# Two transformer layers on eight cores: an earlier query tile, two later waits, and a softmax division spread over three engines

## The edit

Group 0's second query tile goes from the split parts straight into the stack, issued by SyncE part by part, and no longer through memory (its store to memory stays, for the other groups). The last two jobs use other buffers. The list of early events holds all first-half pieces of group 0 ahead of group 1's, and two fewer of group 1's; START falls from 3 to 2. The last SHIFT comes a step later, and the first "LESS" (the subtraction of the high part) two steps after its turn, not one. In the division, ScalarE copies the turned sums to SBUF, VectorE takes the reciprocals there and frees the bank, and GpSimd does the two products. The division of the last group's halves stays on VectorE.

```diff
 def buffer_of(job):
-    return 2 if job == len(JOBS) - 1 else job % 2
+    return {len(JOBS) - 2: 2, len(JOBS) - 1: 0}.get(job, job % 2)
...
 def attention_plan():
-    ahead = [("S", u, n) for u in range(2) for n in range(HG)] + [("S", 0, n) for n in range(HG, len(PIECES) - 1)]
-    ahead += [("S", 1, HG), ("S", 0, len(PIECES) - 1), ("S", 1, HG + 1), ("SHIFT", 0)]
+    ahead = [("S", 0, n) for n in range(SECOND)]
+    ahead += [("S", 1, 0), ("S", 1, 1), ("S", 0, 8), ("S", 0, 9), ("S", 0, 10), ("S", 1, 2), ("S", 0, 11), ("S", 1, 3), ("SHIFT", 0)]
...
-        while given < min(len(queue), rate * (x + 1)) and x >= (queue[given][1] - FIRST + 1) * T + 2:
+        while given < min(len(queue), rate * (x + 1)) and x >= (queue[given][1] - FIRST + 1) * T + 2 \
+                and (queue[given] != ("SHIFT", GROUPS - 1) or x >= PROJECT_AT[0] - 1):
             plan.append(queue[given])
             given += 1
         for i in range(NQT):
             if x == PROJECT_AT[i]:
                 assert given == len(queue)
                 plan.append(("TURN", i))
-            elif x == PROJECT_AT[i] + 1:
+            elif x == PROJECT_AT[i] + NQT - i:
                 plan.append(("LESS", i))
...
-EARLY, START = HG + len(PIECES) + 3, 3
+EARLY, START = HG + len(PIECES) + 1, 2
...
+        def last_queries(eng, n, done):
+            for k, blocks in enumerate(((0, 3, 5), (1, 4), (2,))):
+                eng.wait_ge(S[("hi_r", "mid_r", "low_r")[k]], n + 1)
+                for b in blocks:
+                    eng.dma_start(q_stk[0][b * HD:(b + 1) * HD, :, P:QS], part[buffer_of(n)][0:GF, 0, place(n, k), :]).then_inc(done, 16)
...
             for n in range(len(JOBS)):
-                if n == JOBS.index((5, "k")):
+                if n == JOBS.index((4, "q")):
+                    last_queries(sp, n, tile1_in[0])
+                elif n == JOBS.index((5, "k")):
...
             written(pool, q4)
-            for u in range(2):
-                load_queries(g, u, P, QS, tile1_in[u])
+            load_queries(g, 1, P, QS, tile1_in[1])
...
@@ GpSimd's program @@
+            def divide(u):
+                pool.wait_ge(S["s_read"], S_AT[("OUT", u)] + 1)
+                for i in range(NQT):
+                    last = g.tensor_tensor(on[:, i, u * HG:(u + 1) * HG, :], out_s[:, i, :, 0:HD],
+                                           rsum[:, i, :].unsqueeze(2).broadcast_to([P, HG, HD]), ALU.mult)
+                last.then_inc(S["on_r"], 1)
...
             project_v(T - 1, {1: lambda: sub_job(k6, 1), 2: piece, 3: lambda: spread_all(0), 5: piece, 7: lambda: turn_job(k7), 9: piece})
-            piece()
             sub_job(k7, 0)
             spread_keys(1, 0)
-            piece()
+            early_pieces(2)
             sub_job(k7, 1)
             spread_keys(1, 1)
             piece()
             spread_keys(1, 2)
-            early_pieces(3)
+            piece()
             spread_all(2)
...
@@ ScalarE's program @@
+            def copy_out(u):
+                k = S_AT[("OUT", u)]
+                act.wait_ge(S["s_full"], k + 1)
+                after(act, S["on_r"], u)
+                sc.copy(out_s[:, :, :, :].rearrange("p i h w -> p (i h w)"), ps[:, s_bank(k), 0:QS]).then_inc(S["oc_r"], 1)
...
@@ VectorE's program @@
             def divide(u):
...
-                src = ps[:, s_bank(k), 0:QS].rearrange("p (i h w) -> p i h w", i=NQT, h=HG)
-                v.reciprocal(rsum[:, :, :], src[:, :, :, HD]).then_inc(S["rs_r"], 1)
-                dve.wait_ge(S["rs_r"], u + 1)
-                for i in range(NQT):
-                    last = v.tensor_tensor(on[:, i, u * HG:(u + 1) * HG, :], src[:, i, :, 0:HD],
-                                           rsum[:, i, :].unsqueeze(2).broadcast_to([P, HG, HD]), ALU.mult)
-                last.then_inc(S["s_read"], 1)
+                dve.wait_ge(S["oc_r"], u + 1)
+                after(dve, S["on_r"], u)
+                v.reciprocal(rsum[:, :, :], out_s[:, :, :, HD]).then_inc(S["s_read"], 1)
```

More of the change, by code:

```diff
@@ L179 @@
 SPREADS = ((0, len(JOBS) - 3, 4), (0, len(JOBS) - 1, 4), (1, len(JOBS) - 2, 6), (1, len(JOBS) - 1, 7))
-EARLY_AT = (0, 2 * HG, EARLY - 1 - 2 * HG)
+EARLY_AT = (0, SECOND, EARLY - 1 - SECOND)
 def build(nc, x_d, wq0_d, w0r_d, biases_d, wff_d, lb0_d, wq_d, wk_d, wv_d, wo_d, w1m_d, lb1_d,
@@ L243, in build @@
         rsum = sb("rsum", [P, NQT, HG])
+        out_s = sb("out_s", [P, NQT, HG, OW])
         with ExitStack() as later:
@@ L313, in build @@
             k_full v_full q_full v_r turned_r rope_r roped_r kt_full hi_r hi_sub mid_r mid_sub low_r m_full m_r
-            spread_r stk_full stk_r rows_r ngm_r lgp_r eg_r eqm_r rank_r gsum_r grec_r gate_r mid1_r
-            ones_r pads_r pads_in s_full s_read pm_r nh_r nl_r x_full x_read sel_r pv_done po_r rs_r
+            spread_r stk_full stk_r rows_r ngm_r lgp_r eg_r eqm_r rank_r grec_r gate_r mid1_r
+            ones_r oc_r on_r pads_r pads_in s_full s_read pm_r nh_r nl_r x_full x_read sel_r pv_done po_r rs_r
             tc_full onh_r tc_sub onl_r mct_r y_full y_r y_out""".split()
@@ L566, in _ @@
                 load_queries(g, u, P, QS, tile1_in[u])
+            def divide(u):
[4 more added lines that the diff above has]
+                last.then_inc(S["on_r"], 1)
             for e in PLAN:
+                if e[0] == "OUT":
+                    divide(e[1])
                 if e[0] != "X":
@@ L778, in score_piece @@
                 elif u < FIRST and n == HG:
-                    pe.wait_ge(tile1_in[u], 16 * NPARTS)
+                    pe.wait_ge(tile1_in[u], 16 * (NPARTS if u else NT))
                 elif u < FIRST and n == SECOND:
@@ L884, in turn_done @@
                 if i == NQT:
+                    pe.wait_ge(S["on_r"], GROUPS - 1)
                     te.transpose(s_free(("TURN", i))[:, 0:P], on[:, 0].rearrange("p h d -> p (h d)")[:, DONE_C * P:], ident[:, :]).then_inc(S["s_full"], 1)
@@ L888, in turn_done @@
                     pe.wait_ge(S["mid1_r"], NQT)
+                    pe.wait_ge(S["on_r"], GROUPS - 2)
                 bank = s_free(("TURN", i))
@@ L1058, in job @@
                     act.wait_ge(S["att_r"], 2 * T)
+                elif k == 0 and n == len(JOBS) - 1:
+                    act.wait_ge(parts_out[0], parts_written(JOBS.index((4, "q"))))
+                    act.wait_ge(tile1_in[0], 16 * NT)
                 elif k == 0 and n >= 2:
@@ L1242, in _ @@
                         sc.copy(wo_p[0][:, c, :], wo_raw[:, c, :]).then_inc(S["wo_r"], 1)
+                elif e[0] == "OUT":
+                    copy_out(e[1])
                 elif e[0] == "PV" and e[1] == GROUPS - 1:
@@ L1388, in gates @@
                     dve.wait_ge(S["rank_r"], 3 * i + 3)
-                    v.tensor_reduce(gsum[:, :], ge1, AX.X, ALU.add).then_inc(S["gsum_r"], 1)
+                    v.tensor_reduce(gsum[:, :], ge1, AX.X, ALU.add).then_inc(S["grec_r"], 1)
                 elif n == 8:
-                    dve.wait_ge(S["gsum_r"], i + 1)
+                    dve.wait_ge(S["grec_r"], 2 * i + 1)
                     v.reciprocal(grec[:, :], gsum[:, :]).then_inc(S["grec_r"], 1)
                 elif n == 9:
-                    dve.wait_ge(S["grec_r"], i + 1)
+                    dve.wait_ge(S["grec_r"], 2 * i + 2)
                     v.tensor_scalar(gate1, ge1, grec[:, :], LORA_SCALE, ALU.mult, ALU.mult).then_inc(S["gate_r"], 1)
@@ L1593, in divide_half @@
                 after(dve, S["s_read"], S_AT[("OUT", u - 1)] + 1)
+                dve.wait_ge(S["on_r"], u)
                 src = ps[:, s_bank(k), 0:P].rearrange("p (h w) -> p h w", h=HG)
                 v.reciprocal(rsum[:, i, :], src[:, :, HD]).then_inc(S["rs_r"], 1)
-                dve.wait_ge(S["rs_r"], u + i + 1)
+                dve.wait_ge(S["rs_r"], i + 1)
                 v.tensor_tensor(on[:, i, u * HG:, :], src[:, :, 0:HD],
```

## What the kernel has to compute

```python
def layer_1(x):                                  # x: (2, 1024, 512), after layer 0
    xn = layernorm(x)
    q, k, v = (heads(xn @ w.T, 32) for w in (wq, wk, wv))     # 32 heads of 16
    q, k = rope(q), rope(k)
    s = where(causal, q @ k.T / sqrt(16), -inf)
    attn = softmax(s) @ v                        # softmax divides by the row's sum
    return x + attn.reshape(2, 1024, 512) @ wo.T + top2_lora(xn)
```

## The kernel as it stood

| | before |
|---|---|
| time, median of 3 runs | 254.71 us (254.5 to 255.32) |
| time of the profiled execution | 255.1 us |
| its span on the slowest core | 253.4 us (cores: 252.3 to 253.4) |
| TensorE matmul busy | 229.5 us (91%) |
| VectorE busy | 201.1 us (79%) |
| ScalarE busy | 131.9 us (52%) |
| GpSimd busy | 121.4 us (48%) |

### Its profile

How to read it: one execution, slowest core, us unless ns; L and a number is a source line. 1 busy time by engine, 2 the same in 40 slices (tenths; PEclk the granted TensorE clock), 3 DMA queues, 4 the chain that set the end, 5 groups by cost and what they waited for, 6 DMA issues and landing times.

```text
span 253.4 us, 4949 instructions; the slowest of 8 cores (252.3 to 253.4 us)
## 1 busy us (share of the span) xinstructions
PE 229.5 (91%) x1713; PEld 156.7 (62%) x1713; DVE 201.1 (79%) x487; ACT 131.9 (52%) x246; POOL 121.4 (48%) x135
## 2 busy tenths in 40 slices
PE   4588697899989999999988999999999999999993
PEld 1355465578767777878856666666556566556651
DVE  2585789899999998978989978799899999883112
ACT  3475773753734728262162562565565566776220
POOL 4707692786496978997831159312112111155100
PEclk9999997999999999999999999999999999999996
DMA  6998009720022200203305457766866364000002
GB/s 120 296 256 279 6 18 246 175 62 0 3 62 63 48 14 6 58 0 73 70 17 119 104 96 140 132 100 134 160 127 118 72 128 162 9 3 3 0 3 83
DMA packets 31063, 22.60 MB, mean 89 GB/s; under 512 B 22164, under 2 KB 25524, under 8 KB 30646
## 3 DMA queue, kind: packets, MB, share of 16 engines
q1 hardware_dynamic: 30334, 21.72, 36.5%
q0 software_dynamic: 704, 0.56, 1.7%
HBM read 17.62 MB, written 4.46 MB: 87 GB/s over the span
## 4 chain that ended last, share of the span: by engine, by line
PE 65%; DVE 17%; issue 5%; POOL 5%; DMA 3%; ACT 3%; SPq 1%; POOLq 0%; DVEq 0%; ACTq 0%
PE ps L598 23%; PE ps L866 8%; PE ps L800 8%; PE ps L842 7%; PE ps L604 3%; DMA raw<-in_w0r 3%; POOL prod_qk L503 3%; PE ps L610 3%; DVE ps L1326 3%; PE ps L927 2%; DVE ps L1308 2%; PE ps L848 1%; PE ps L691 1%; PE ps L724 1%; POOL prod_av L514 1%
## 5 line engine op out<-in xcount | busy, mean ns | idle before, releaser
L1222 ACT ACTIVATE probs<-ps 128x1024 f32<-128x1024 f32 (+3 forms) x64 | 43.8, 709 | 30.3 <-PE ps L842 18.0
L576 POOL TENSOR_SCALAR_AFFINE_SELECT probs<-probs 128x512 f32<-128x512 f32 x16 | 10.2, 637 | 64.3 <-ACT probs L1222 64.3
L503 POOL TENSOR_TENSOR prod_qk<-qkv 128x1024 f32<-128x1024 f32 x16 | 37.9, 2381 | 4.4 <-DVE ps L1326 3.2
L1547 DVE CUSTOM_DVE_ANT_0 masked<-ps,stair 128x512 bf16<-128x512 f32 x56 | 36.9, 688 | 3.8 <-PE ps L800 3.3
L514 POOL TENSOR_TENSOR prod_av<-pe,qkv 128x1024 f32<-128x1024 f32 x15 | 35.5, 2387 | 6.9 <-ACT pe L1101 6.9
L800 PE MATMUL ps<-k_stk,q_stk 96*128 96x512 bf16 x88 | 30.2, 384 | 0.5 <-DVE pmx L1547 0.2
L842 PE MATMUL ps<-q_stk,k_stk 98*128 98x256 bf16 (+5 forms) x256 | 30.2, 232 | 0.0
L842 PEld LDWEIGHTS ps<-q_stk,k_stk 98*128 98x128 bf16 x256 | 20.1, 98 | 10.4 <-issue 1.4
L479 POOL TENSOR_TENSOR rstd<-vare,neg_half 128x1 f32<-128x1 f32 x16 | 8.8, 551 | 36.2 <-DVE vare L1272 33.8
L866 PE MATMUL ps<-probs,vpad 128*32 128x256 f32 (+5 forms) x512 | 24.3, 306 | 0.0
L1062 ACT CAST part<-ps 128x512 bf16<-128x512 f32 x30 | 17.5, 585 | 10.8 <-PE ps L610 6.7
(11 more groups left out here) (210 smaller groups left out, 532.7 us busy)
## 6 DMA issues: line engine op xcount, KB each, us to landing
kparts<-part SPq DMA_DIRECT2D x16, 192.0 KB, 3.4
xs<-in_x SPq DMA_DIRECT2D x8, 256.0 KB, 6.8
k_stk<-kparts SPq DMA_DIRECT2D x4, 384.0 KB, 5.2
k_stk<-kparts SPq DMA_DIRECT2D x10, 128.0 KB, 4.7
k_stk<-kparts SPq DMA_DIRECT2D x6, 192.0 KB, 4.4
raws<-in_wq SPq DMA_DIRECT2D x4, 256.0 KB, 5.3
raws<-in_wff SPq DMA_DIRECT2D x4, 256.0 KB, 8.8
raws<-in_wk SPq DMA_DIRECT2D x1, 1024.0 KB, 8.5
```

The lines of the kernel that those rows point to most:

```text
L503: g.tensor_tensor(prod_qk[:, d:d + h], q[:, d:d + h].unsqueeze(2).broadcast_to([P, h, HD, HKV]), k.unsqueeze(1).broadcast_to([P, h, HD, HK ...
L1222: sc.activation(probs[:, n % P_RING, :, q0:QS], src, ACT.Exp, scale=SM_SCALE).then_inc(S["x_read"], 1)
L1547: v.tensor_tensor_reduce(masked[:, k % 2, :], src, stair[:, :], 1.0, -3.0e38, ALU.add, ALU.max, col).then_inc(S["s_read"], 1)
```

## Forecast, written ahead of the run

It took nearly full TensorE and VectorE, tied by three shared banks, to bound the kernel. First step -1.0, loop +1.0, division 0, waits -0.8 us: sum -0.8 us, 253.9 us, range 252.9 to 255.2 us.

## On the chip

Change in run time: +2.8%.

The changed kernel takes 262.45 us (median; the kernel before 254.68 us beside it): a ratio of 1.028, 95% interval 1.026 to 1.031. It is slower by 7.8 us, where 0.8 us faster was forecast. The profiled execution of the changed kernel took 262.33 us. One of the six executions took 285.01 us, with the four cores of one die at a mean clock of 0.81 to 0.83; the kernel before has such executions too (269.04 us), and the ratios leave them out.

What follows compares the result with a forecast made beforehand.

Steps and rivals of the forecast that it cites:

- Three pieces moved: Group 1's score pieces go from before the first attention step into the loop: 1.0 us earlier, 1.0 longer, near zero.
- The strongest way to lose: In the loop, three more pieces hold the banks and ScalarE's copy lengthens turns: +1.2 us, 255.9 us; slower given 0.15.
- term for the copy: In the loop, ScalarE's copy for the division lengthens each turn by 0.2 us: +1.2 us in the losing case.
- The division: In seven groups VectorE waits for ScalarE's copy, then does only the reciprocal; the bank comes free no sooner: about zero.
- The two waits: TensorE's waits: 0.45 us before the last group's shift half covered, 0.60 before the high part's subtraction fully; gain 0.8 us.

## Review

### Why the prediction was wrong

The main cause: the change moved three score pieces from before the first attention step into the loop, and this left TensorE idle at places that the pieces had covered. That idle time cost 2 to 3 us by itself, and after it TensorE's clock fell to 1.2 GHz on most cores; two such falls cost the slowest core 4.3 us more. The new early order alone, on the kernel before, took 262.38 us, as much as the whole change (262.45; before 254.7). With the early order undone and the rest of the change kept, the time was 254.9 us, a ratio of 0.999. With the order kept, but the idle time before the last keys arrive filled by repeated matmuls and all later pieces at their old steps, it was 1.004 of the kernel before, and no core lost its clock.

Point by point:

- *Three pieces moved: the first step 1.0 us earlier, the loop 1.0 us longer, sum zero.* This is the step that failed. It added up TensorE's time for the pieces (1.14 us by its own rows, 0.60 + 2 x 0.27) and took it as the time they hold. From the turn of the last key tile to the first attention step, the kernel before needs 9.60 us on every core (core 2: 156.26 to 165.86) and the changed one 9.69 on a core with its full clock (core 2: 155.62 to 165.31): nothing was gained. Two of the pieces had stood in the time in which ScalarE copies the last keys into the stack; without them TensorE stands idle there for 0.67 us. From the first step to the first of group 7, the two later waits included, the loop was to take 0.2 us more; on core 2 it went from 65.0 to 67.9 us, 2.9 us more. The waits before SHIFT (which needs the maxima of all score pieces of its group) went from 0.4 us to 3.7 (2.5 for the shift's own values, 1.2 for the reciprocal): in groups 1 and 2 the last score piece now comes one step before its SHIFT and not two, with a maximum (0.69 us) and three small steps of VectorE between them, and behind the weighted values, in which VectorE gets nothing to do.
- *The strongest way to lose was put at VectorE's work: +1.2 us, 255.9 us.* It named the right parts, three more pieces in the loop and the copy, but as a load on VectorE. But VectorE was less busy after (64.3 us of the 90 from 160 us on, on core 2, for 67.4; 2.5 of the difference are the products that GpSimd took): it was no load but a chain, TensorE to VectorE to TensorE, at the wrong step. Its term for the copy, 1.2 us, is 0.2 us in six groups, where seven have the copy.
- *TensorE's clock was not in the sum at all.* In the kernel before it is full through this stretch, so 0.67 and 1.32 us idle looked like 0.67 and 1.32 us. On core 1 the clock was at 0.57 and 0.50 in the two stretches of 3 us after the first, 0.55 after the second, and the falls cost 2.75 and 1.52 us there beside core 2, which kept its clock. Three repeated matmuls that filled the first idle time took the first fall away on all eight cores, and 3.6 us off the time. The Trainium skill, TensorE: Matmul & The Clock Gate, "A second HAM failure mode: psum-queue depth-cycling", describes a kernel whose frequent short idle times between groups of matmuls send the clock back and forth between its two levels. The traces here show falls after single idle times of 0.67 and 1.32 us, and none after one of 1.19 us between them.
- *The division: about zero.* VectorE does wait for the copy, as was said (4.5 us in seven groups, copy 0.372 us each), but the result is worse than zero: with the early order undone TensorE waited 0.7 us for the reciprocal that frees the bank, where it never waited before, and the loop was 0.20 us shorter, of 0.84 us that the two later waits gave, so the division took 0.64. With the order kept, putting the division back on VectorE made the loop 0.4 us shorter on cores that kept their clock. The time was then 260.66 us for 262.45; how much of the rest is the division's, and how much the chance of which cores lost their clock, is not shown.
- *The two waits: 0.8 us gained.* Right: 0.60 us became none, and 0.45 became 0.21 with the early order undone.

Left open: why a core keeps its clock after the same idle time that takes down another's (core 2 of the changed kernel has the 0.67 and the 1.32 us, and no fall), and why the 1.19 us took none down. The direct second query tile and the division were not run alone on the kernel before; with the first idle time and the misplaced SHIFTs taken away, all that remained came to 0.4%, with the gain of the two later waits in it.

### What to carry to other kernels

A piece of work on the bounding engine may be worth more than its time: ask what other engine's work it covers where it stands, and what will stand bare when it goes. When an ordered list is shifted by a few entries, go through every entry that waits for its neighbour (here SHIFT behind the last piece of its group), since the sum of the work doesn't show that. And with TensorE near full, an idle time that the change opens can cost more than its length: here 0.67 us cost 2.75 us more on a core that lost its clock after it, and 1.32 us cost 1.52 more. Which of them do is read from the granted clock by core.

### What the runs showed of the hardware

An idle time of 0.67 us was followed by half the clock on six of eight cores in the profiled execution of the changed kernel, and on two of eight with the early order alone. With that idle time filled by repeated matmuls, 0.41 us were left at nearly the same place, and no core fell there. The length alone does not decide: 1.19 us before SHIFT 1 was followed by no fall on any core in the profiled execution of the changed kernel, or of the early order alone. Each fall shows directly in equal work: the same twelve small matmuls took 0.87 us on the core that kept its clock and 1.51 us on one that did not (timeline of cores 2 and 1 of the changed kernel):

```profile
163.12 0.87 PE L711 MATMUL ps<-part,spread 64*96 64x128 bf16 x12
```

```profile
163.81 1.51 PE L711 MATMUL ps<-part,spread 64*96 64x128 bf16 x12
```

The falls differ from core to core and from execution to execution, and the time is that of the slowest of eight. With the early order alone five of eight cores kept their clock in the profiled execution, and yet all four executions took 262.06 to 262.49 us: falls that most cores are spared still set the time.
